# Causal attention as one straight list of steps: diagonal blocks alternate with full blocks, and TensorE's outputs run two steps behind the scores

## The chip, the cores and the metric

The kernel runs on one core of a Trainium2 chip. The metric is device time in microseconds (us). Before the change three runs took 1933.72, 1936.51 and 1945.41 us, so the median is 1936.51 us. The profile is of one more execution, which took 1941.14 us.

## The reference

One transformer layer on x of shape (4, 2048, 256). What matters here is its attention:

```python
q = rope((xn @ Wq.T).reshape(b, n, 16, 16).transpose(0, 2, 1, 3))   # k alike, v without rope
scores = einsum('bhqd,bhkd->bhqk', q, k) / 16 + causal_mask           # -10000 above the diagonal
out = einsum('bhqk,bhkd->bhqd', softmax(scores), v)
x = x + out.transpose(0, 2, 1, 3).reshape(b, n, 256) @ Wo.T + bo
```

There are 4 batches of 2048 tokens and 16 heads of width 16. A layer norm and the projections stand ahead of it, and a mixture of eight experts (two chosen for each token) behind it. The change touches neither.

## The kernel before

The program has three stages one after the other, each a block of its own for all engines: `project` (layer norm, q, k, v, rope), `attend`, and `experts`. A fourth block, `attend_unbounded`, is branched past when the scores are known to be small, as they are here.

`attend` works on **groups**: four heads of one batch, so 4 x 4 = 16 groups. A group's q, k and v lie in SBUF in one of two buffers (`groups[0]`, `groups[1]`). The queries of a group are cut into four **chunks** c = 0 to 3 of 512, the keys into **key blocks** kb of 128. A **step** is one chunk against one key block: chunk c has 4c full blocks and then four **diagonal blocks**, in which the causal mask bites. A group has 4 + 8 + 12 + 16 = 40 steps, 24 full ones and 16 diagonal ones. The t-th diagonal block has only the columns from 128t on: 512, 384, 256 and 128 columns. They are called D1 to D4 here, and the four of one chunk a **diagonal set**; there are 64 sets.

The work of step n, for four heads:

- TensorE, line 728, `scores(m)`: two heads at a time, so m = 2n and 2n + 1, two matmuls each, into one of three score slots of two PSUM banks. `scores(m)` waits until ScalarE's exp m - 3 is done (`probs_ready`), since that one read the slot last.
- ScalarE, line 771: one exp for each m, of 128 x 1024 in a full step and in D1, 128 x 768, 512 and 256 in D2, D3 and D4, from the slot into one of eight `probs` buffers.
- GpSimd (POOL), line 785: in diagonal steps alone, one multiplication by a triangle for each m.
- TensorE, line 744, `outputs(n)`: probs times v for the four heads, added up over the chunk's steps in PSUM bank 6 + c % 2. It waits for the two exps of step n, and for the two masks where step n is diagonal.
- VectorE, lines 801 to 810, once a chunk is complete: copy out of PSUM, spread the sums, reciprocal, multiply. The next user of that PSUM bank waits for the copy.
- SyncE: four stores for each finished chunk; after a group's last chunk it loads the group after next into the freed buffer (13 DMAs).

Before, all engines run a hardware loop of 8 iterations over two groups each; 80 steps are written out in the body. In the body TensorE's order is: scores 0, 1, 2, and then for each n `scores(2n+3)`, `outputs(n-1)`, `scores(2n+4)`. At the end of the body `outputs` of the last step comes by itself, and the next iteration's scores 0, 1, 2 come behind it. The steps are in the order of chunks, full blocks first, then D1 to D4, then the next chunk.

Of the kernel before, what the change touches and what calls it, by code (L numbers as in the profile page):

```python
# [9 lines left out]
ALU = mybir.AluOpType  # L10
# [15 lines left out]
R = 3  # L26
# [6 lines left out]
SCORE_BOUND = 60.0  # L33
WEIGHT_BOUND = 1e6
LEAD = 2


def done(n):

    return n + 1 + LEAD  # L40
# [575 lines left out]
        nc.gpsimd.tensor_tensor(self.cent_s[:], self.cent_n[:], self.cent_half[:], ALU.pow).then_inc(self.cent_rooted, 1)  # L616


def attend(nc, ctx, tri, bounded, bank, parts_dram, v_dram, att_dram, groups, chunks, parts_stored, v_stored, weights,
           weight_sources):  # L620

# [30 lines left out]
    o_stored = [sem(f"b_o_stored{i}") for i in range(2)]  # L652


    steps = [(c, kb) for c in range(NC) for kb in range((c + 1) * TT)]
    GS = len(steps)

    body_steps = [(u, c, kb) for u in range(2) for c, kb in steps]
    SB = len(body_steps)
    on_diagonal = [kb >= c * TT for _, c, kb in body_steps]  # L660
    MB = 2 * sum(on_diagonal)
    last_of_chunk = [kb == (c + 1) * TT - 1 for _, c, kb in body_steps]

    def slot(m):

# [6 lines left out]
    with nc.Block() as block:  # L672
        @block.sync
        def _(sp):
            weights.load(sp, tri_sb, tri, tri_loaded, *weight_sources)
            for u in range(2):

                sp.wait_ge(v_stored[u], 16 * TT * (NCH // 2 + 1))
                sp.wait_ge(parts_stored[u], 16 * 4 * (NCH // 2 + 1))
            with where(sp, bounded, 1):  # L680
                def stores(b, g):
                    for c in range(NC):
                        k = c % 2
                        wait_alone(sp, o_ready, done(b * NG * NC + g * NC + c), passed)
                        for j in range(JH):
                            row = (g * JH + j) * HD
                            sp.dma_start(att_dram[bass.ds(b * NC + c, 1), row:row + HD, :].rearrange("o d t -> (o d) t"),
                                         o_norm[k][j * 2 * HD:j * 2 * HD + HD, :]).then_inc(o_stored[k], 16)

                for u in range(2):  # L690
                    sp.sem_inc(o_stored[u], 16 * JH)
                load_heads(sp, groups[1], parts_dram, v_dram, 0, 1)

                def sequence(b, last):
                    for g in range(NG):
                        stores(b, g)
                        if g + 2 < NG or not last:
                            wait_alone(sp, steps_summed, (b * NG + g + 1) * GS, passed)
                            load_heads(sp, groups[g % 2], parts_dram, v_dram, b + (g + 2) // NG, (g + 2) % NG)
                        if g == NG - 2 and last:  # L700

                            sp.wait_ge(steps_summed, (b * NG + g + 1) * GS)
                            for k in range(2):
                                sp.wait_ge(o_stored[k], 16 * JH * (NG * NC // 2 + 1))
                            for n in range(2):
                                chunks.load(sp, n, n)

                with sp.Fori(0, B - 1) as b:
                    sequence(b, False)
                sequence(B - 1, True)  # L710
                for k in range(2):
                    sp.wait_ge(o_stored[k], 16 * JH * (B * NG * NC // 2 + 1))

        @block.tensor
        def _(pe):
            with where(pe, bounded, 1):
                with pe.Fori(0, B * NG // 2) as i:
                    def scores(m):

                        u, c, kb = body_steps[m // 2]  # L720
                        if m % (2 * GS) == 0:
                            pe.wait_ge(qkv_loaded[u], 16 * LOADS * (i + 1))
                        if m >= 3:
                            pe.wait_ge(probs_ready, i * 2 * SB + m - 2)
                        off = first_column(c, kb)
                        for side in range(SIDES):
                            of = slice(side * ROWS, side * ROWS + R * HD)
                            mm = pe.matmul(slot(m)[:, side, off:CH], k_sb[u][of, m % PAIRS, kb * P:(kb + 1) * P],  # L728
                                           q_sb[u][of, m % PAIRS, c * CH + off:(c + 1) * CH], start=True, stop=True)
                        mm.then_inc(scores_summed, 1)  # L730

                    def outputs(n):

                        u, c, kb = body_steps[n]
                        if on_diagonal[n]:
                            pe.wait_ge(probs_masked, i * MB + 2 * sum(on_diagonal[:n + 1]))
                        else:
                            pe.wait_ge(probs_ready, i * 2 * SB + 2 * n + 2)
                        if kb == 0:

                            pe.wait_ge(o_copied, two_before(i * 2 * NC + u * NC + c))
                        off = first_column(c, kb)
                        for j in range(JH):
                            mm = pe.matmul(bank[2 * HD * j:2 * HD * (j + 1), 6 + c % 2, off:CH], v_sb[u][:, kb, j, :],  # L744
                                           probs[(2 * n + j // 2) % PB][:, j % 2, off:CH],
                                           start=(kb == 0), stop=last_of_chunk[n])
                        mm.then_inc(steps_summed, 1)

                    scores(0)
                    scores(1)  # L750
                    scores(2)
                    for n in range(SB):
                        if n + 1 < SB:
                            scores(2 * n + 3)
                        if n >= 1:
                            outputs(n - 1)
                        if n + 2 < SB:
                            scores(2 * n + 4)
                    outputs(SB - 1)

        @block.scalar
        def _(act):
            with where(act, bounded, 1):
                with act.Fori(0, B * NG // 2) as i:
                    for m in range(2 * SB):
                        u, c, kb = body_steps[m // 2]
                        act.wait_ge(scores_summed, i * 2 * SB + m + 1)
                        if m >= PB:
                            act.wait_ge(steps_summed, i * SB + (m - PB) // 2 + 1)
                        off = first_column(c, kb)  # L770
                        nc.scalar.activation(probs[m % PB][:, :, off:CH], slot(m)[:, :, off:CH], ACT.Exp,  # L771
                                             scale=1.0 / HD).then_inc(probs_ready, 1)

        @block.gpsimd
        def _(pool):
            weights.root(nc, pool)
            with where(pool, bounded, 1):
                pool.wait_ge(tri_loaded, 16)
                with pool.Fori(0, B * NG // 2) as i:
                    for m in range(2 * SB):  # L780
                        u, c, kb = body_steps[m // 2]
                        if on_diagonal[m // 2]:
                            off = first_column(c, kb)
                            pool.wait_ge(probs_ready, i * 2 * SB + m + 1)
                            nc.gpsimd.tensor_tensor(probs[m % PB][:, :, off:off + P], probs[m % PB][:, :, off:off + P],  # L785
                                                    tri_sb[:], ALU.mult).then_inc(probs_masked, 1)

        @block.vector
        def _(dve):
            dve.sem_inc(o_copied, LEAD)  # L790
            dve.sem_inc(o_ready, LEAD)
            weights.prepare(nc, dve)
            with where(dve, bounded, 1):
                with dve.Fori(0, B * NG // 2) as i:
                    for n in range(SB):
                        if not last_of_chunk[n]:
                            continue
                        u, c, _ = body_steps[n]
                        k, q = c % 2, u * NC + c
                        dve.wait_ge(steps_summed, i * SB + n + 1)  # L800
                        nc.vector.tensor_copy(o_sb[k][:], bank[:, 6 + k, :]).then_inc(o_copied, 1)  # L801
                        wait_alone(dve, o_copied, done(i * 2 * NC + q), passed)

                        nc.vector.stream_shuffle(sums[:], o_sb[k][:], [HD + r % HD for r in range(2 * HD)])\
                          .then_inc(norm_step, 1)
                        dve.wait_ge(norm_step, i * 4 * NC + 2 * q + 1)
                        nc.vector.reciprocal(sums[:], sums[:]).then_inc(norm_step, 1)  # L807
                        dve.wait_ge(norm_step, i * 4 * NC + 2 * q + 2)
                        dve.wait_ge(o_stored[k], 16 * JH * (i * NC + q // 2 + 1))
                        nc.vector.tensor_tensor(o_norm[k][:], o_sb[k][:], sums[:], ALU.mult).then_inc(o_ready, 1)  # L810


def attend_unbounded(nc, ctx, causal, bounded, ident_sb, bank, parts_dram, v_dram, att_dram, groups, chunks):
# [687 lines left out]
```

## Time and profile before

| | |
|---|---|
| median of three runs | 1936.51 us (1933.72 to 1945.41) |
| the profiled execution, and its span | 1941.14 us, 1939.2 us |
| attention, first exp to last copy out of PSUM | 262.62 to 1419.02 us of the span |
| TensorE busy | 1727.6 us, 89% of the span |
| ScalarE busy | 1415.7 us, 73%; 1024.7 us of it the 1280 exps |
| VectorE, GpSimd busy | 947.4 us (49%), 758.2 us (39%) |
| mean granted TensorE clock | 0.94 |

Times inside the span are us from the first instruction. PE is TensorE's matmuls, PEld its weight loads, ACT is ScalarE, DVE VectorE, POOL GpSimd, SPq the DMA queue that SyncE fills. A busy PE is not a PE at its peak: matmuls overlap, so the distance from one start to the next is read, not the duration. Consecutive exps overlap too: an exp of 128 x 1024 takes about 1.02 us when it comes alone, and a train of them takes less for each. The clock column has 1.00 for 2.4 GHz and 0.50 for 1.2 GHz. "issue" is a wait that the profile puts down to no other engine.

### The profile page before, as it was taken

What the parts mean: (1) busy time and instruction counts of PE and PEld (TensorE: products, weight loads), DVE (VectorE), ACT (ScalarE), POOL (GpSimd) and SP (SyncE); (2) the same over time, 40 slices, a digit from 0 to 9 for tenths busy, and PEclk for the clock granted to TensorE, in tenths of its full rate; (3) what the DMA queues carried; (4) which work ended last, traced back from release to release, by engine and by line L of the source; (5) the groups of instructions that cost most, each with busy time, mean ns of one, the idle gap of its engine ahead of it and who ended that gap; (6) DMA issues with size and microseconds to landing.
All of it is one profiled execution on the core that took longest, in us unless ns stands there. A gap on an engine that the chain in (4) does not pass through costs nothing. (4 is left out here: it accounts for less than half of the span.)

```text
span 1939.2 us, 37411 instructions
## 1 busy us (share of the span) xinstructions
PE 1727.6 (89%) x11815; PEld 894.4 (46%) x11815; DVE 947.4 (49%) x1737; ACT 1415.7 (73%) x1843; POOL 758.2 (39%) x779
## 2 busy tenths in 40 slices
PE   5787549989989989989989989989938999999998
PEld 4666512323322323323323323323327888888887
DVE  6898623322422422422422322332326787887887
ACT  3444338989979989979979979979935655655653
POOL 2555521422432332332233233233235555555562
PEclk9989868989989989989989979989969999999999
DMA  4888993633632642641651650650110202212101
GB/s 155 271 287 276 256 217 61 96 49 55 96 53 51 96 57 47 99 60 41 99 66 34 99 70 30 99 71 30 55 38 11 66 32 65 65 32 65 53 23 33
DMA packets 105997, 167.70 MB, mean 86 GB/s; under 512 B 10940, under 2 KB 72548, under 8 KB 97380
## 3 DMA queue, kind: packets, MB, share of 16 engines
q1 hardware_dynamic: 105828, 165.57, 39.6%
q8 instruction: 91, 1.49, 0.3%
q14 instruction: 78, 0.64, 0.1%
HBM read 98.41 MB, written 67.11 MB: 85 GB/s over the span
## 5 line engine op out<-in xcount | busy, mean ns | idle before, releaser
L771 ACT ACTIVATE b_probs<-bank 128x1024 f32<-128x1024 f32 (+3 forms) x1280 | 1024.7, 1002 | 105.7 <-PE bank L728 98.7
L785 POOL TENSOR_TENSOR b_probs<-b_probs,b_tri 128x256 f32<-128x256 f32 x512 | 365.9, 744 | 784.1 <-ACT b_probs L771 783.4
L744 PE MATMUL bank<-b_probs,b_v 128*32 128x512 f32 (+3 forms) x5120 | 625.7, 562 | 17.1 <-POOL b_probs L785 17.1
L728 PE MATMUL bank<-b_q,b_k 48*128 48x512 f32 (+3 forms) x2560 | 544.2, 472 | 88.6 <-issue 59.6
L728 PEld LDWEIGHTS bank<-b_q,b_k 48*128 48x128 f32 x2560 | 239.3, 195 | 673.5 <-ACT b_probs L771 581.4
L801 DVE COPY b_o<-bank 128x512 f32<-128x512 f32 x64 | 44.3, 692 | 764.0 <-PE bank L744 762.4
L1283 POOL TENSOR_TENSOR c_hid<-c_hid 128x512 fp32r<-128x512 f32 x128 | 165.3, 1292 | 194.6 <-ACT c_hid L1230 194.4
L1425 DVE SCALAR_TENSOR_TENSOR c_acc<-bank,c_gates,c_acc 128x256 f32<-128x256 f32 x448 | 191.8, 474 | 66.8 <-PE bank L1138 66.8
L807 DVE RECIPROCAL b_sums<-b_sums 128x512 f32<-128x512 f32 x64 | 214.6, 3353 | 2.2
L1227 ACT ACTIVATE c_hid<-bank,c_b 128x512 f32<-128x512 f32 x128 | 88.3, 690 | 168.7 <-PE bank L1127 168.1
L1127 PE MATMUL bank<-c_xnT,c_w 128*128 128x512 f32 x768 | 203.4, 402 | 8.0 <-DVE c_xnT L1325 8.0
L1138 PE MATMUL bank<-c_w,c_hid 128*128 128x256 f32 x1536 | 207.7, 285 | 0.0
L1138 PEld LDWEIGHTS bank<-c_w,c_hid 128*128 128x128 f32 x1536 | 194.2, 188 | 10.2 <-issue 3.1
L744 PEld LDWEIGHTS bank<-b_probs,b_v 128*32 128x32 f32 x5120 | 102.4, 110 | 177.5 <-issue 121.1
L1127 PEld LDWEIGHTS bank<-c_xnT,c_w 128*128 128x128 f32 x768 | 137.1, 190 | 35.1 <-issue 7.1
L326 PE MATMUL bank<-a_xnT,a_w 128*128 128x512 f32 x384 | 105.2, 427 | 29.0 <-DVE a_xnT L474 24.9
L425 POOL TENSOR_TENSOR a_parts<-a_rot,a_parts 128x1024 fp32r<-128x1024 f32 x32 | 76.8, 2402 | 84.0 <-ACT a_parts L375 84.0
L326 PEld LDWEIGHTS bank<-a_xnT,a_w 128*128 128x128 f32 x384 | 76.3, 205 | 47.8 <-DVE a_xnT L474 23.1
L375 ACT CAST a_parts<-a_rot 128x1024 fp32r<-128x1024 f32 x32 | 33.6, 1049 | 76.1 <-DVE a_rot L489 36.1
L1230 ACT CAST c_hid<-c_hid 128x512 fp32r<-128x512 f32 x128 | 79.4, 620 | 4.1
L364 ACT ACTIVATE a_xn<-a_x,a_shift,a_rstd 128x256 f32<-128x256 f32 x64 | 33.2, 590 | 35.7 <-DVE a_shift L468 35.7
L1094 PE MATMUL bank<-c_wo,c_att 128*128 128x256 f32 x384 | 53.2, 290 | 4.2 <-POOL c_att L1272 4.2
(115 smaller groups left out, 1151.2 us busy)
## 6 DMA issues: line engine op xcount, KB each, us to landing
parts_dram<-a_parts SPq DMA_DIRECT2D x64, 512.0 KB, 4.5
b_q<-parts_dram SPq DMA_DIRECT2D x96, 256.0 KB, 9.0
b_k<-parts_dram SPq DMA_DIRECT2D x96, 256.0 KB, 18.2
v_dram<-a_v SPq DMA_DIRECT2D x64, 256.0 KB, 3.0
b_v<-v_dram SPq DMA_DIRECT2D x16, 1024.0 KB, 24.9
a_x<-x SPq DMA_DIRECT2D x16, 512.0 KB, 5.8
att_dram<-b_on SPq DMA_DIRECT2D x256, 32.0 KB, 2.7
c_att_sb<-att_dram SPq DMA_DIRECT2D x16, 512.0 KB, 4.4
```

The costliest lines, as they stand in the source:

```text
L326: mm = pe.matmul(bank[:, 2 + t, :], w[a][:, k, t * P:(t + 1) * P], xnT[u][z][:, k, :], start=(k + i == 0), stop=(k == KD - 1 and i == 2))
L728: mm = pe.matmul(slot(m)[:, side, off:CH], k_sb[u][of, m % PAIRS, kb * P:(kb + 1) * P], q_sb[u][of, m % PAIRS, c * CH + off:(c + 1) * CH], ...
L744: mm = pe.matmul(bank[2 * HD * j:2 * HD * (j + 1), 6 + c % 2, off:CH], v_sb[u][:, kb, j, :], probs[(2 * n + j // 2) % PB][:, j % 2, off:CH ...
L771: nc.scalar.activation(probs[m % PB][:, :, off:CH], slot(m)[:, :, off:CH], ACT.Exp, scale=1.0 / HD).then_inc(probs_ready, 1)
L785: nc.gpsimd.tensor_tensor(probs[m % PB][:, :, off:off + P], probs[m % PB][:, :, off:off + P], tri_sb[:], ALU.mult).then_inc(probs_masked, 1)
L807: nc.vector.reciprocal(sums[:], sums[:]).then_inc(norm_step, 1)
L1127: mm = pe.matmul(bank[:, e % 2, :], w1_sb[a][:, k, e, :], xnT[u][z][:, k, :], start=(k + i == 0), stop=(k == KD - 1 and i == 2))
L1138: mm = pe.matmul(bank[:, Y_BANKS[m % 3], (t % 2) * D:(t % 2 + 1) * D], hid[a][:, e, t * P:(t + 1) * P], w2_sb[z][:, e, :], start=(i == 0), ...
L1227: nc.scalar.activation(hid32[e % HB][:], bank[:, e % 2, :], ACT.Gelu, bias=b1_sb[:, e:e + 1])\
L1230: nc.scalar.copy(hid[0][:, e, :], hid32[e % HB][:]).then_inc(hid_high, 1)
L1283: nc.gpsimd.tensor_tensor(hid[1][:, e, :], hid32[e % HB][:], hid[0][:, e, :].bitcast(F32), ALU.subtract).then_inc(hid_ready, 1)
L1425: ins = nc.vector.scalar_tensor_tensor(out=acc[u][:, t], in0=bank[:, Y_BANKS[m % 3], (t % 2) * D:(t % 2 + 1) * D], scalar=gates[u][:, t, e ...
```

## The change

The loop goes: all 640 steps of all groups are written out, in a new order, with constants in the waits. `step_order` makes the order. Each set's four diagonal blocks alternate with four full blocks of another chunk: chunk 1's with those of chunk 2, chunk 2's and then chunk 0's with those of chunk 3, and chunk 3's with chunk 1 of the next group. Eight of a group's 24 full blocks come in runs of four without diagonal blocks between them. `outputs` runs two steps behind instead of one (`BEHIND`). The two PSUM banks are handed out to whichever chunk begins, and VectorE and SyncE go by the order in which chunks finish. SyncE's first loads for the experts stage come after group 8 instead of group 14.

```diff
+BEHIND = 2
+def step_order():
+    order, ending = [], []
+    def alternate(diagonal, full):
+        for d, f in zip(diagonal, full):
+            order.extend((d, f))
+    for g in range(B * NG):
+        full = [[(g, c, kb) for kb in range(c * TT)] for c in range(NC)]
+        diagonal = [[(g, c, c * TT + t) for t in range(TT)] for c in range(NC)]
+        if ending:
+            alternate(ending, full[1])
+        else:
+            order.extend(full[1])
+        alternate(diagonal[1], full[2])
+        order.extend(full[2][TT:])
+        alternate(diagonal[2], full[3])
+        alternate(diagonal[0], full[3][TT:])
+        order.extend(full[3][2 * TT:])
+        ending = diagonal[3]
+    order.extend(ending)
+    return order
...
+    for n, (g, c, _) in enumerate(steps):
+        if first_of[g, c] == n:
+            k = [x is None or last_of[x] < n for x in holder].index(True)
+            half[g, c] = k
+            freed_by[g, c] = 0 if holder[k] is None else finished.index(holder[k]) + 1
+            holder[k] = (g, c)
...
-                with pe.Fori(0, B * NG // 2) as i:
...
+                    if first_of[g, c] == n and freed_by[g, c]:
+                        pe.wait_ge(o_copied, freed_by[g, c])
...
+                scores(0)
+                scores(1)
+                scores(2)
+                for n in range(len(steps)):
+                    if n + 1 < len(steps):
+                        scores(2 * n + 3)
+                    if n >= BEHIND:
+                        outputs(n - BEHIND)
+                    if n + 2 < len(steps):
+                        scores(2 * n + 4)
+                for n in range(len(steps) - BEHIND, len(steps)):
+                    outputs(n)
...
-                with act.Fori(0, B * NG // 2) as i:
-                    for m in range(2 * SB):
+                for m in range(2 * len(steps)):
...
+                    if last_of[g, c] == group_end[g] and g + 2 < B * NG:
+                        sp.wait_ge(steps_summed, group_end[g] + 1)
+                        load_heads(sp, groups[g % 2], parts_dram, v_dram, (g + 2) // NG, (g + 2) % NG)
+                    if last_of[g, c] == group_end[g] and g == 2 * NG:
+                        for k in range(2):
+                            sp.wait_ge(o_stored[k], 16 * JH * ((z + 1) // 2))
+                        for n in range(2):
+                            chunks.load(sp, n, n)
```

## Rows read from the trace of the kernel before

**Rows 1.** The page, DMA queues that fetch instructions: packets, MB, share of 16 engines.
```profile
q8 instruction: 91, 1.49, 0.3%
q14 instruction: 78, 0.64, 0.1%
```
**Rows 2.** Waits: engine, line, what it waited for, us in total, times, longest.
```profile
PEld bank L728 <- ACT b_probs L771: 581.4, 993, 1.7
ACT b_probs L771 <- PE bank L728: 98.7, 90, 6.0
```
**Rows 3.** Timeline of full blocks: start, us, engine, line, operation, [idle before <- cause].
```profile
303.86 0.73 PE L728 MATMUL bank<-b_q,b_k 48*128 48x512 f32 x4
304.53 1.06 PE L744 MATMUL bank<-b_probs,b_v 128*32 128x512 f32 x8
305.52 0.73 PE L728 MATMUL bank<-b_q,b_k 48*128 48x512 f32 x4
...
353.82 0.91 PE L728 MATMUL bank<-b_q,b_k 48*128 48x512 f32 x4
...
355.65 0.91 PE L728 MATMUL bank<-b_q,b_k 48*128 48x512 f32 x4
```
**Rows 4.** Timeline of chunk 1 of a group and the start of chunk 2.
```profile
349.48 12.45 ACT L771 ACTIVATE b_probs<-bank 128x1024 f32<-128x1024 f32 x16 [0.66 <-PE bank L728]
...
358.83 4.90 POOL L785 TENSOR_TENSOR b_probs<-b_probs,b_tri 128x256 f32<-128x256 f32 x7 [0.18 <-ACT b_probs L771]
...
360.82 0.44 PE L728 MATMUL bank<-b_q,b_k 48*128 48x128 f32 x4
361.19 0.85 PE L744 MATMUL bank<-b_probs,b_v 128*32 128x384 f32 x8
361.97 0.73 PE L728 MATMUL bank<-b_q,b_k 48*128 48x512 f32 x4
362.59 12.94 ACT L771 ACTIVATE b_probs<-bank 128x1024 f32<-128x1024 f32 x14 [0.66 <-PE bank L728]
```
**Rows 5.** Timeline of VectorE: copies of finished chunks, around two ends of the loop body.
```profile
345.65 0.69 DVE L801 COPY b_o<-bank 128x512 f32<-128x512 f32 x1 [21.87 <-PE bank L744]
...
351.48 0.69 DVE L801 COPY b_o<-bank 128x512 f32<-128x512 f32 x1
...
412.48 0.69 DVE L801 COPY b_o<-bank 128x512 f32<-128x512 f32 x1 [21.62 <-PE bank L744]
...
427.63 0.69 DVE L801 COPY b_o<-bank 128x512 f32<-128x512 f32 x1 [9.45 <-PE bank L744]
...
441.05 0.69 DVE L801 COPY b_o<-bank 128x512 f32<-128x512 f32 x1 [7.60 <-PE bank L744]
...
1274.89 0.69 DVE L801 COPY b_o<-bank 128x512 f32<-128x512 f32 x1 [21.63 <-PE bank L744]
...
1290.08 0.69 DVE L801 COPY b_o<-bank 128x512 f32<-128x512 f32 x1 [9.49 <-PE bank L744]
```
**Rows 6.** Timeline behind the first end of the loop body.
```profile
415.65 1.54 PE L728 MATMUL bank<-b_q,b_k 48*128 48x512 f32 x6 [3.24 <-issue]
...
422.06 0.66 ACT L771 ACTIVATE b_probs<-bank 128x256 f32<-128x256 f32 x2 [1.26 <-PE bank L728]
...
424.52 1.94 ACT L771 ACTIVATE b_probs<-bank 128x1024 f32<-128x1024 f32 x2 [1.80 <-PE bank L728]
```
**Rows 7.** Windows: us, busy PE, PEld, DVE, ACT, POOL, granted clock, DMA share, GB/s.
```profile
345.00:352.00 7.00, 6.47 (x60) 2.31 (x58) 6.03 (x6) 6.21 (x10) 5.43 (x8) 1.00 0.00 0
415.00:431.00 16.00, 14.63 (x70) 5.24 (x72) 6.32 (x6) 10.69 (x14) 6.02 (x8) 0.50 0.67 94
262.00:318.00 56.00, 46.32 (x298) 14.64 (x296) 22.34 (x24) 39.94 (x52) 21.91 (x25) 0.77 0.78 147
```
**Rows 8.** Timeline of GpSimd in the first group.
```profile
283.59 10.18 POOL L785 TENSOR_TENSOR b_probs<-b_probs,b_tri 128x256 f32<-128x256 f32 x8 [8.80 <-ACT b_probs L771]
```

More of the change, by code:

```diff
@@ L652, in attend @@
     o_stored = [sem(f"b_o_stored{i}") for i in range(2)]
[L655 to L662, printed above, removed]
+    steps = step_order()
+    first_of, last_of = {}, {}
+    for n, (g, c, kb) in enumerate(steps):
+        first_of.setdefault((g, c), n)
+        last_of[g, c] = n
+    finished = sorted(last_of, key=last_of.get)
+    group_end = [max(last_of[g, c] for c in range(NC)) for g in range(B * NG)]
+    on_diagonal = [kb >= c * TT for _, c, kb in steps]
+    masks_by = [0]
+    for diagonal in on_diagonal:
+        masks_by.append(masks_by[-1] + 2 * diagonal)
+    half, freed_by = {}, {}
+    holder = [None, None]
+    for n, (g, c, _) in enumerate(steps):
[4 more added lines that the diff above has]
+            holder[k] = (g, c)
     def slot(m):
@@ L680, in _ @@
             with where(sp, bounded, 1):
[L681 to L688, printed above, removed]
@@ L690, in _ @@
-                for u in range(2):
-                    sp.sem_inc(o_stored[u], 16 * JH)
-                load_heads(sp, groups[1], parts_dram, v_dram, 0, 1)
[L694 to L706, printed above, removed]
@@ L708, in _ @@
-                with sp.Fori(0, B - 1) as b:
-                    sequence(b, False)
-                sequence(B - 1, True)
+                load_heads(sp, groups[1], parts_dram, v_dram, 0, 1)
+                for z, (g, c) in enumerate(finished):
+                    sp.wait_ge(o_ready, z + 1)
+                    for j in range(JH):
+                        row = (g % NG * JH + j) * HD
+                        sp.dma_start(att_dram[g // NG * NC + c, row:row + HD, :],
+                                     o_norm[z % 2][j * 2 * HD:j * 2 * HD + HD, :]).then_inc(o_stored[z % 2], 16)
+                    if last_of[g, c] == group_end[g] and g + 2 < B * NG:
[6 more added lines that the diff above has]
+                            chunks.load(sp, n, n)
@@ L711, in _ @@
                 for k in range(2):
-                    sp.wait_ge(o_stored[k], 16 * JH * (B * NG * NC // 2 + 1))
+                    sp.wait_ge(o_stored[k], 16 * JH * len(finished) // 2)
         @block.tensor
@@ L716, in _ @@
             with where(pe, bounded, 1):
-                with pe.Fori(0, B * NG // 2) as i:
[L718 to L759, printed above, removed]
@@ new lines, in scores @@
+                def scores(m):
+                    g, c, kb = steps[m // 2]
+                    if m % 2 == 0 and first_of[g, c] == m // 2:
+                        pe.wait_ge(qkv_loaded[g % 2], 16 * LOADS * (g // 2 + 1))
+                    if m >= 3:
+                        pe.wait_ge(probs_ready, m - 2)
+                    off = first_column(c, kb)
+                    for side in range(SIDES):
+                        of = slice(side * ROWS, side * ROWS + R * HD)
+                        mm = pe.matmul(slot(m)[:, side, off:CH], k_sb[g % 2][of, m % PAIRS, kb * P:(kb + 1) * P],
+                                       q_sb[g % 2][of, m % PAIRS, c * CH + off:(c + 1) * CH], start=True, stop=True)
+                    mm.then_inc(scores_summed, 1)
@@ new lines, in outputs @@
+                def outputs(n):
+                    g, c, kb = steps[n]
+                    if on_diagonal[n]:
+                        pe.wait_ge(probs_masked, masks_by[n + 1])
+                    else:
+                        pe.wait_ge(probs_ready, 2 * n + 2)
+                    if first_of[g, c] == n and freed_by[g, c]:
+                        pe.wait_ge(o_copied, freed_by[g, c])
+                    off = first_column(c, kb)
+                    for j in range(JH):
+                        mm = pe.matmul(bank[2 * HD * j:2 * HD * (j + 1), 6 + half[g, c], off:CH], v_sb[g % 2][:, kb, j, :],
+                                       probs[(2 * n + j // 2) % PB][:, j % 2, off:CH],
+                                       start=(first_of[g, c] == n), stop=(last_of[g, c] == n))
+                    mm.then_inc(steps_summed, 1)
@@ L763, in _ @@
             with where(act, bounded, 1):
-                with act.Fori(0, B * NG // 2) as i:
-                    for m in range(2 * SB):
[L766 to L772, printed above, removed]
+                for m in range(2 * len(steps)):
+                    _, c, kb = steps[m // 2]
+                    act.wait_ge(scores_summed, m + 1)
+                    if m >= PB:
+                        act.wait_ge(steps_summed, (m - PB) // 2 + 1)
+                    off = first_column(c, kb)
+                    nc.scalar.activation(probs[m % PB][:, :, off:CH], slot(m)[:, :, off:CH], ACT.Exp,
+                                         scale=1.0 / HD).then_inc(probs_ready, 1)
         @block.gpsimd
@@ L778, in _ @@
                 pool.wait_ge(tri_loaded, 16)
[L779 to L786, printed above, removed]
+                for m in range(2 * len(steps)):
+                    _, c, kb = steps[m // 2]
+                    if on_diagonal[m // 2]:
+                        off = first_column(c, kb)
+                        pool.wait_ge(probs_ready, m + 1)
+                        nc.gpsimd.tensor_tensor(probs[m % PB][:, :, off:off + P], probs[m % PB][:, :, off:off + P],
+                                                tri_sb[:], ALU.mult).then_inc(probs_masked, 1)
@@ L788, in _ @@
         @block.vector
         def _(dve):
-            dve.sem_inc(o_copied, LEAD)
-            dve.sem_inc(o_ready, LEAD)
             weights.prepare(nc, dve)
             with where(dve, bounded, 1):
[L794 to L810, printed above, removed]
@@ new lines, in _ @@
+                for z, (g, c) in enumerate(finished):
+                    k = z % 2
+                    dve.wait_ge(steps_summed, last_of[g, c] + 1)
+                    nc.vector.tensor_copy(o_sb[k][:], bank[:, 6 + half[g, c], :]).then_inc(o_copied, 1)
+                    dve.wait_ge(o_copied, z + 1)
+                    nc.vector.stream_shuffle(sums[:], o_sb[k][:], [HD + r % HD for r in range(2 * HD)]).then_inc(norm_step, 1)
+                    dve.wait_ge(norm_step, 2 * z + 1)
+                    nc.vector.reciprocal(sums[:], sums[:]).then_inc(norm_step, 1)
+                    dve.wait_ge(norm_step, 2 * z + 2)
+                    if z >= 2:
+                        dve.wait_ge(o_stored[k], 16 * JH * (z // 2))
+                    nc.vector.tensor_tensor(o_norm[k][:], o_sb[k][:], sums[:], ALU.mult).then_inc(o_ready, 1)
```

## The prediction

> **What bounds the kernel now.** I read the page first: attention, 1156.4 us from the first exp to the last copy, is most of the span, and nothing outside it is changed but the place of four loads. Then I read the waits. TensorE's weight loads for scores wait for ScalarE 993 times, 581.4 us in all; ScalarE waits for scores 90 times, 98.7 us [rows 2]. So ScalarE sets the pace, and what can be won is the time in which it stands. The timeline of full blocks confirms it: steps come every 1.83 us while ScalarE is behind, so an exp costs 0.917, but where TensorE is free to run its own work is 0.67 for the scores and 0.99 for the outputs, 1.66 a step [rows 3]. TensorE has a tenth of its time to spare there, no more.
>
> ScalarE stands in three places. (a) At each diagonal set: 0.66 us in front of the next chunk [rows 4]. (b) At the seven turns of the loop: warm, chunk 0 is copied 5.83 us behind chunk 3 of the group before; across a turn 15.15 [rows 5]. The reader should see why: TensorE drains, idles 3.24 us, and its clock is then granted at 0.50 for 16 us, in which ScalarE is busy 10.69 [rows 6, 7]. (c) In the first group: ScalarE is busy 39.94 of the first 56 us, with the clock at 0.77 [rows 7] and eight masks taking 10.18 us [rows 8], where seven took 4.90 later [rows 4].
>
> **ScalarE's floor.** A pair of 256-wide exps takes 0.66 with the first at its full latency. A pair of 1024 takes 1.94, which is 1.02 and 0.917, so 0.10 of an exp is hidden in a train [rows 6]; the second 256 therefore adds about 0.28. On a line between 0.28 and 0.917 the exps of 512 and 768 cost 0.49 and 0.70. A diagonal set is then 2 x (0.917 + 0.70 + 0.49 + 0.28) = 4.77 us. Chunk 1, with eight more exps of 0.917, should take 12.1; its distance to the next chunk is 362.59 - 349.48 = 13.11 [rows 4]. So a set loses 1.0 us now: 0.66 is visible, 0.10 is the overlap lost at the restart, the rest is short waits inside the row.
>
> **What the change does, by parts.**
>
> *The loop goes.* Seven turns, from 15.15 to 15.19 us (the first and the last; the smallest is 14.17, the seven add up to 106.2) against 7 x 5.83 = 40.8: 65.4 us. The chunk behind a turn is slow as well, 13.42 in place of 13.11 [rows 4, 5], over the seven 3.5 us in all. Together 69 us. The table loads and the drained pipeline lie inside this. On the Trainium skill, Runtime: NRT & Kernel Launch, section Instruction fetch mechanics: a taken branch out of the fetched window breaks the prefetch, and straight code is streamed; by that rule alone the turns are worth only the stall, 7 x 3.24 = 23 us, and the time would be 46 us above mine. The trace has the slow clock behind the stall too, and I go by the intervals.
>
> *The order at a set.* Where does ScalarE wait now? TensorE's order is `scores(2n+3)`, `outputs(n-2)`, `scores(2n+4)`. Let step n be full, n + 1 diagonal and n + 2 full; then n - 2 is full too. From the end of the first exp of step n, TensorE does one score of the diagonal block, a full `outputs` of 0.99, and then the scores of the full step, whose exp starts 0.62 after they begin (361.97 to 362.59). A score of 128 columns holds TensorE for half of 361.19 - 360.82, that is 0.18 [rows 3, 4]. With D4: 0.18 + 0.99 + 0.62 = 1.79. ScalarE meanwhile has 0.917 + 2 x 0.28, less the overlap of 0.10: 1.37. It waits 0.42. With D3 (a score of 0.23, on a line to the 0.33 of a full one): 1.84 against 1.80, 0.04. With D2, 1.89 against 2.22: no wait. The hand-over from ScalarE to TensorE is in no row; I round 0.46 up to 0.6 for it, in place of 1.0 a set. Of the 0.4 I count 0.35, since the 1.0 was read from one chunk: 64 x 0.35 = 22 us. The unknown, whether TensorE's line-up really is that tight, is bounded by 0 (ScalarE never waits) and by 0.42 in each of the 256 pairs; I take the worked value, which is nearest to the 0.66 seen in front of chunks.
>
> *Outputs two behind.* No instruction is added. It hides the masks: two at 0.70 each [rows 4] end about 1.3 us behind the exps of D4, and the outputs come behind a full step's exps, some 2 us later. A probs buffer is wanted again four steps on, when `outputs` is two behind: `scores(2n+4)` stands behind `outputs(n-2)` anyway. Cost nothing; without that cover it is the wait between TensorE and POOL at a chunk's end.
>
> *PSUM banks and VectorE's chain.* The tightest case is chunk 0 taking over chunk 2's bank one full step, 1.83 us, after its last outputs; the copy needs 0.69 [rows 5]. Chunks finish at least eight steps apart, over 10 us, and VectorE's chain is shorter than the 5.83 us at which chunks finish today. Nothing. SyncE's queue has the same 13 loads per group and 256 stores; a group's data has a group's time, 65 us, to land. The experts' four first loads come earlier, where no one waits for them. Nothing.
>
> *The start.* Full blocks first, at half clock. One cold stretch of 16 us loses 16 - 10.69 = 5.3 [rows 7], and slow masks up to 10.18 - 8 x 0.70 = 4.6 [rows 8], of which two steps of slack hide most. Now 16 us of 56 are lost, some 3 of them to the ordinary waits at the three sets; I take 7 us lost afterwards in place of 13: 6 us gained, bounds 0 and 10.
>
> **Sum.** 69 + 22 + 6 = 97 us. As a check from the other side: a group's 48 exps of full blocks at 0.917 and four sets of 4.77 + 0.6 make 65.5; 16 of them 1048, and 7 at the start, 1055 in place of 1156; the last outputs behind the last exp are the same few us before and after. The profiled execution has 1941.1 (4.6 above the median), so 1844 against it and 1839 against the median: **1842 us**, its own range 1815 to 1868.
>
> **The rivals.**
>
> *ScalarE never waits* (0.08). TensorE has slack in the runs of full blocks and may hold it over. For it: a pair's worth of work on TensorE is no longer than on ScalarE. Against it: only three score slots, each freed by an exp. 1842 - 64 x 0.6 = 1804.
>
> *Every pair waits* (0.10). If the wait of 0.42 stood at all four pairs of a set, a set would lose 1.7: 64 x 1.1 = 70 us more, 1912. Half of that gives 1877. For it: TensorE's own work per set, on lines through the spacings (scores 0.67 to 0.37, outputs 0.99 and 0.78 downwards) [rows 3, 4] 2.1 and 2.7, equals ScalarE's 4.77. Against it: the full partner gives it 0.17 back.
>
> *The straight line isn't fed* (0.06; that is, the loop's stops go but waits for code take their place). 91 and 78 packets of instructions came in before [rows 1]. Bounds: nothing for each, as inside the bodies of 80 steps, and the 3.24 us of a turn for each of the 91, 295 us. It decides at about one microsecond each: 1842 + 91 = 1933, no gain left. Against it: the packets are far more than the first pass through the code would ask for, so the bodies' code is fetched anew as well, and their full steps keep to 1.83 us [rows 3].
>
> *Slower: TensorE loses its clock in the alternating stretches* (0.05). A drop costs 5.3 us [rows 7]; 18 drops eat the 97 us, and one for each set makes 64 x 5.3 = 340, some 2180 us. The place is D3 and D4, where TensorE idles for exps or masks. Against it: at the end of a group the four diagonal blocks stand alone, TensorE is busy 6.47 of 7 us, and the clock is 1.00 [rows 7]. The Trainium skill, TensorE: Matmul & The Clock Gate, section A second HAM failure mode: psum-queue depth-cycling, speaks for it: short idles between groups of matmuls that cycle through PSUM banks made the clock swing. No stretch inside a body shows that here.
>
> **How the numbers follow.** Forecast 0.71, rivals in their order 0.08, 0.10, 0.06 and 0.05. The range 1812 to 1890 takes the forecast with its bounds and the lower half of the second rival (1877 and below); the first, at 1804, lies outside. About 1% is what a measurement of this kernel can tell from no change. Faster by over 1% (below 1917): the forecast, the first rival, most of the second and some of the third, 0.90. Within 1%: 0.04. Slower: the fourth and the worst of the third, 0.06.
>
> **What would show it.** Attention about 1058 us from the first exp to the last copy; no table load but one, no stretch at clock 0.50 between the first group and the end; groups finishing every 65.5 us; ScalarE waiting for scores once a set, about 0.5, in front of the full step behind D4, and hardly behind D3; no mask wait on TensorE. A ScalarE idle that returns at every pair, "issue" waits spread over the stage, or clock 0.50 within it would make the forecast wrong.

## The result, and the profile after

The changed kernel takes 1835.61 us (median of four runs, 1834.14 to 1837.86) against 1938.51 us of four runs of the kernel before on the same chip: a ratio of 0.947, 95% interval 0.944 to 0.950. It is faster by some 103 us; 97 was forecast, with 1842 us. The profiled execution took 1834.14 us with a span of 1832.3. All but about 2 us of the gain lies in attention: from the first exp at 261.85 to the last copy at 1313.66 it takes 1051.8 us in place of 1156.4.

ScalarE now waits for scores 65 times, 25.5 us in all; before it was 98.7 [rows 2]. The waits of the kernel after (engine, line, what it waited for, us, times, longest):

```profile
PEld bank L751 <- ACT b_probs L793: 462.1, 784, 1.7
...
ACT b_probs L793 <- PE bank L751: 25.5, 65, 0.8
```

The timeline of ScalarE after, over one group (80 exps). Each row is a train of exps without a gap; the bracket is the only wait in front of it:

```profile
301.93 12.32 ACT L793 ACTIVATE b_probs<-bank 128x1024 f32<-128x1024 f32 x16 [0.38 <-PE bank L751]
314.63 19.66 ACT L793 ACTIVATE b_probs<-bank 128x1024 f32<-128x1024 f32 x24 [0.38 <-PE bank L751]
334.67 12.32 ACT L793 ACTIVATE b_probs<-bank 128x1024 f32<-128x1024 f32 x16 [0.38 <-PE bank L751]
347.38 19.66 ACT L793 ACTIVATE b_probs<-bank 128x1024 f32<-128x1024 f32 x24 [0.38 <-PE bank L751]
```

There is one wait of 0.38 for each diagonal set, where [rows 4] had 0.66. Eight alternating steps take 12.70 us (314.63 - 301.93), and with four full blocks more 20.04 (334.67 - 314.63). A group has two of each, 65.5 us, as the prediction's check had it.

What TensorE does in front of that wait (timeline after; 334.67 above is the exp that waits):

```profile
332.71 0.50 PE L751 MATMUL bank<-b_q,b_k 48*128 48x128 f32 x4
333.14 1.07 PE L766 MATMUL bank<-b_probs,b_v 128*32 128x512 f32 x8
334.13 0.73 PE L751 MATMUL bank<-b_q,b_k 48*128 48x512 f32 x4
334.79 0.64 PE L766 MATMUL bank<-b_probs,b_v 128*32 128x256 f32 x8
```

The scores of D4, then a full `outputs` of 0.99 us, then the scores of the full step, whose exp starts 0.54 later.

The windows after (us; busy PE, PEld, DVE, ACT, POOL; granted clock; DMA share; GB/s), the first answering to the last of [rows 7]:

```profile
262.00:318.00 56.00, 54.03 (x378) 16.79 (x375) 22.44 (x23) 53.21 (x66) 19.07 (x25) 0.91 0.74 139
320.00:1310.00 990.00, 959.58 (x7256) 310.11 (x7248) 332.40 (x302) 966.61 (x1211) 348.80 (x484) 1.00 0.45 71
```

For 990 us the clock is 1.00, without a break. In the first 56 us ScalarE is busy 53.21 in place of 39.94. The instruction fetches (the page after, answering to [rows 1]) became fewer, not more:

```profile
q8 instruction: 73, 1.20, 0.3%
q14 instruction: 47, 0.39, 0.1%
```

### The profile page after: what moved, and what is told of

Read it like the earlier page. It is cut to its first block and busy times, and to the rows that moved or that the text cites. A ratio compares the mean times of both kernels' runs of the same rounds, so it can differ in the third digit from the quotient of the medians.

```text
span 1832.3 us, 33023 instructions
## 1 busy us (share of the span) xinstructions
PE 1664.3 (91%) x11815; PEld 885.2 (48%) x11815; DVE 944.9 (52%) x1737; ACT 1405.6 (77%) x1836; POOL 763.1 (42%) x779
## 5 line engine op out<-in xcount | busy, mean ns | idle before, releaser
L793 ACT ACTIVATE b_probs<-bank 128x1024 f32<-128x1024 f32 (+3 forms) x1280 | 1023.1, 962 | 26.2 <-PE bank L751 25.5
L806 POOL TENSOR_TENSOR b_probs<-b_probs,b_tri 128x256 f32<-128x256 f32 x512 | 370.4, 740 | 676.7 <-ACT b_probs L793 676.6
L766 PE MATMUL bank<-b_probs,b_v 128*32 128x512 f32 (+3 forms) x5120 | 601.3, 542 | 0.5 <-POOL b_probs L806 0.5
L751 PE MATMUL bank<-b_q,b_k 48*128 48x512 f32 (+3 forms) x2560 | 502.7, 447 | 67.4 <-issue 34.6
L751 PEld LDWEIGHTS bank<-b_q,b_k 48*128 48x128 f32 x2560 | 228.5, 184 | 607.2 <-ACT b_probs L793 462.1
```

The lines of the kernel that those rows point to most:

```text
L751: mm = pe.matmul(slot(m)[:, side, off:CH], k_sb[g % 2][of, m % PAIRS, kb * P:(kb + 1) * P], q_sb[g % 2][of, m % PAIRS, c * CH + off:(c + 1 ...
L766: mm = pe.matmul(bank[2 * HD * j:2 * HD * (j + 1), 6 + half[g, c], off:CH], v_sb[g % 2][:, kb, j, :], probs[(2 * n + j // 2) % PB][:, j % ...
```

## The experiments

The change has three parts: the loop goes, the order of steps is new, and `outputs` runs two behind. The first four of the six kernels take them apart; all times stand against 1939.98 us of the kernel before on their chip, from seven runs.

**One behind.** The changed kernel with one line changed:

```diff
-BEHIND = 2
+BEHIND = 1
```

> The changed kernel with outputs one step behind in place of two; the order of steps stays. Theory A (ScalarE's 0.38 us wait behind each D4 is TensorE's line-up: a score of D4, a full outputs of 0.99, the full scores): with one behind, D3's outputs (0.57) stand in that window in place of a full one, so the wait shrinks to 0.1 to 0.2 and the kernel gains about 64 x 0.36 = 23 us, to 1812. Theory B (two behind is what hides GpSimd's masks): TensorE now waits for masks behind D3 and D4, ScalarE stands again as at the chunk ends before, and the kernel loses 64 x 0.4 = 25 us, to 1860.

Measured: 1808.82 us, ratio 0.933 (0.931 to 0.935). This is 27 us less than the changed kernel. Theory A said 23; theory B fell. The timeline around D4 has D3's `outputs` (0.57 us from start to start) in place of a full one, and ScalarE shows no listed wait behind D4:

```profile
341.77 9.26 ACT L793 ACTIVATE b_probs<-bank 128x1024 f32<-128x1024 f32 x12
...
344.86 0.44 PE L751 MATMUL bank<-b_q,b_k 48*128 48x128 f32 x4
345.23 0.64 PE L766 MATMUL bank<-b_probs,b_v 128*32 128x256 f32 x8
345.80 0.73 PE L751 MATMUL bank<-b_q,b_k 48*128 48x512 f32 x4
346.06 1.43 POOL L806 TENSOR_TENSOR b_probs<-b_probs,b_tri 128x256 f32<-128x256 f32 x2 [1.16 <-ACT b_probs L793]
```

Further on, all the exps that the window from 400 to 440 us shows, 51, stand in one train:

```profile
399.72 40.85 ACT L793 ACTIVATE b_probs<-bank 128x1024 f32<-128x1024 f32 x51
```

ScalarE's waits for scores are down to 1.5 us, both in the first group (waits of this kernel):

```profile
ACT b_probs L793 <- PE bank L751: 1.5, 2, 0.7
```

Not all of the loss is gone. By the copies of finished chunks, eight alternating steps take 12.30 us (380.54 - 368.24) and twelve 19.62, against 12.70 and 20.04 in the changed kernel. That is 0.4 us less for each set, 26 us for the 64 of them, and still 0.2 above the floor of 12.1 that the prediction worked out:

```profile
368.24 0.69 DVE L816 COPY b_o<-bank 128x512 f32<-128x512 f32 x1 [14.04 <-PE bank L766]
...
380.54 0.69 DVE L816 COPY b_o<-bank 128x512 f32<-128x512 f32 x1 [6.20 <-PE bank L766]
...
400.16 0.69 DVE L816 COPY b_o<-bank 128x512 f32<-128x512 f32 x1 [14.03 <-PE bank L766]
```

TensorE waits for GpSimd three times here, 1.4 us in all: once in the first group, and twice in the very last diagonal set, which has no full blocks between its diagonal ones. Everywhere else a full block stands between two diagonal ones, and the masks are done in time one step behind as well.

**Outputs first.** The changed kernel, two behind, with `outputs` moved up by one place:

```diff
-                    if n + 1 < len(steps):
-                        scores(2 * n + 3)
                     if n >= BEHIND:
                         outputs(n - BEHIND)
+                    if n + 1 < len(steps):
+                        scores(2 * n + 3)
```

> The changed kernel with outputs(n-2) put ahead of scores(2n+3) in place of behind it. Theory A (line-up): the full outputs then runs while ScalarE is still in the step before, and behind D4 only the 0.62 from scores to exp remains against 2 x 0.28 less 0.10; the wait falls from 0.38 to about 0.2 or less, 1812 to 1822. Theory C (TensorE's amount of work sets the pace in the alternating stretches, not its order): no change, 1835.

Measured: 1812.71 us, ratio 0.935 (0.933 to 0.937), 23 us less than the changed kernel and within the 1812 to 1822 of theory A. Theory C fell: TensorE does the same work, only earlier. Here too the window from 400 to 440 us shows one train, of 50 exps (timeline of this kernel):

```profile
399.33 40.95 ACT L793 ACTIVATE b_probs<-bank 128x1024 f32<-128x1024 f32 x50
```

**Straight line, old order.** One behind, with

```diff
 def step_order():
-    order, ending = [], []
...
-    return order
+    return [(g, c, kb) for g in range(B * NG) for c in range(NC) for kb in range((c + 1) * TT)]
-BEHIND = 2
+BEHIND = 1
```

> The loop removed alone: straight line, old order of steps, outputs one behind. If the intervals across the seven turns are what the loop costs (69 us with the slow clock behind each): 1938 - 69 = 1869. If a turn costs only its stall of 3.24 us: 1915. If the alternating order is what keeps the clock up: 1938 and stretches at 0.50 remain. The first group should lose as much as before.

Measured: 1875.55 us, ratio 0.967 (0.965 to 0.969): without the loop the kernel is 64 us faster. The clock keeps 1.00 in this old order too (window 320 to 1340 us of this kernel), so it is not the alternation that keeps it up:

```profile
320.00:1340.00 1020.00, 991.98 (x7332) 314.42 (x7332) 334.02 (x305) 976.60 (x1223) 340.48 (x485) 1.00 0.43 69
```

The copies of finished chunks, answering to [rows 5], here across what was a turn of the loop (418.45 to 424.20) and across a place that never was one (351.67 to 357.43):

```profile
351.67 0.69 DVE L795 COPY b_o<-bank 128x512 f32<-128x512 f32 x1 [22.05 <-PE bank L745]
357.43 0.69 DVE L795 COPY b_o<-bank 128x512 f32<-128x512 f32 x1 [0.16 <-PE bank L745]
370.45 0.69 DVE L795 COPY b_o<-bank 128x512 f32<-128x512 f32 x1 [7.43 <-PE bank L745]
...
418.45 0.69 DVE L795 COPY b_o<-bank 128x512 f32<-128x512 f32 x1 [22.05 <-PE bank L745]
424.20 0.69 DVE L795 COPY b_o<-bank 128x512 f32<-128x512 f32 x1 [0.16 <-PE bank L745]
```

Both intervals are 5.75 us to within 0.01. The first group did not lose the same as before: once TensorE stood for VectorE's first copy, which comes only when VectorE has prepared the experts' weights (waits of TensorE in the window 262 to 320):

```profile
PE bank L745 <- DVE b_o L795: 12.5, 1, 12.5
```

Chunk 2 of the first group is copied at 324.04 us, where the kernel before had 317.94. These 6 us are why the loop shows 64 us and not 70. They come of a second difference that this kernel has from the one before. The code that hands out the two PSUM banks gives a chunk the first bank whose chunk has ended. In the old order a chunk begins only when the one before it has ended, so all 64 chunks get the same bank, where the kernel before took two in turn, and chunk 1 has to wait for the copy of chunk 0. Later this costs no listed wait: behind 320 us TensorE waits for no copy.

**Straight line, old order, two behind.** As above, but `BEHIND = 2` stays.

> Straight line, old order of steps, outputs two behind. Theory A (line-up): behind D4 the next chunk's scores now come after D2's outputs (0.78) in place of D3's (0.57), so every set loses 0.2 more than with one behind: about 13 us above the run with one behind, 1882. Theory B (masks): the waits for masks at the chunk ends go, 0.4 a set, 25 us below the run with one behind, 1845.

Measured: 1896.65 us, ratio 0.978 (0.976 to 0.980), 21 us above the run with one behind. Theory A had the direction and said 13; theory B fell a second time. In place of 0.66, ScalarE now waits 0.87 or 1.00 at the end of a chunk. The timeline of ScalarE in this kernel, and behind it the same two places in the straight line of one behind:

```profile
417.84 4.88 ACT L772 ACTIVATE b_probs<-bank 128x1024 f32<-128x1024 f32 x8 [0.87 <-PE bank L730]
423.71 12.37 ACT L772 ACTIVATE b_probs<-bank 128x1024 f32<-128x1024 f32 x16 [1.00 <-PE bank L730]
```

```profile
416.50 5.03 ACT L772 ACTIVATE b_probs<-bank 128x1024 f32<-128x1024 f32 x8 [0.66 <-PE bank L730]
422.20 12.37 ACT L772 ACTIVATE b_probs<-bank 128x1024 f32<-128x1024 f32 x16 [0.66 <-PE bank L730]
```

By the intervals in front of the copies of chunks 0 to 3, a group takes 67.6 us in place of 66.8 (6.21, 13.23, 20.57 and 27.58 against 5.75, 13.03, 20.36 and 27.63), which is 13 us for 16 groups, theory A's sum. The other 8 us are the clock, which dips in this stage: ten chunks are longer than their like, by 0.7 to 1.0 us each and 7.7 together. Across one dip chunk 2 takes 21.28 us (575.98 to 597.26 us) in place of 20.57. The stage, and one dip, in the windows of this kernel:

```profile
320.00:1365.00 1045.00, 1001.59 (x7366) 316.42 (x7358) 338.23 (x305) 981.07 (x1228) 344.03 (x485) 0.98 0.42 67
577.00:581.00 4.00, 4.00 (x22) 0.98 (x22) 3.93 (x3) 3.53 (x5) 0.00 (x0) 0.57 0.99 121
```

**Drained, and drained long.** What makes a turn of the loop cost 9.4 us (15.15 between two copies in [rows 5], 5.75 in the straight line)? The next two kernels are the straight line in the old order, one behind, with TensorE's list cut at the seven places where the loop turned. Times stand against 1939.86 us of the kernel before, from seven runs.

```diff
-                scores(0)
-                scores(1)
-                scores(2)
-                for n in range(len(steps)):
...
+                for first in range(0, len(steps), 80):
+                    end = first + 80
+                    scores(2 * first)
+                    scores(2 * first + 1)
+                    scores(2 * first + 2)
+                    for n in range(first, end):
+                        if n + 1 < end:
+                            scores(2 * n + 3)
+                        if n >= first + 1:
+                            outputs(n - 1)
+                        if n + 2 < end:
+                            scores(2 * n + 4)
+                    outputs(end - 1)
```

Drained long has this besides, ahead of `scores(2 * first)`:

```diff
+                    if first:
+                        pe.wait_ge(norm_step, first // 80 * 16)
```

> The straight line in the old order with one behind, but with TensorE drained at the seven places where the loop turned: the outputs of the last step come by themselves, and only then the next scores 0, 1, 2; no branch and no stall. Theory S (the turn costs mostly its stall of 3.24 us and the slow clock behind it): each drain shows ScalarE standing some 3 us in place of 0.66, the clock stays at 1.00, 7 x 2.5 = 18 us over the straight line's 1875.6: 1893. Theory D (the drain itself, with TensorE waiting for the masks of D3 and D4, is enough to lose the clock): 0.50 for about 16 us behind each, 7 x 9.4 = 66 us: 1941.

> The same with an idle TensorE at the seven places: before scores 0 it waits until VectorE has the reciprocals of the last chunk, about 5 us behind the last outputs (the loop's stall was 3.24); still no branch. Theory S: idling alone brings the clock to 0.50 as at the loop's turns; each place costs the loop's 9.4 and 1.8 more, 7 x 11 = 78 us over 1875.6: 1954. Theory F (the slow clock comes of the branch and the code's refetching, not of idling): the clock stays at 1.00 and a place costs 2.5 + 5, 7 x 7.5 = 53 us: 1928.

Measured: drained 1913.06 us, ratio 0.986 (0.985 to 0.988), which is 37.5 us above the straight line, in the middle between the two theories; drained long 1950.13 us, 1.005 (1.004 to 1.007), 75 us above it, where theory S had 78 and theory F 53. The place of the first cut in the drained kernel (timeline):

```profile
418.46 0.64 PE L745 MATMUL bank<-b_probs,b_v 128*32 128x256 f32 x8 [0.36 <-POOL b_probs L786]
...
419.83 0.43 PE L745 MATMUL bank<-b_probs,b_v 128*32 128x128 f32 x8 [0.73 <-POOL b_probs L786]
...
420.19 0.90 PE L730 MATMUL bank<-b_q,b_k 48*128 48x512 f32 x6
...
420.73 4.33 ACT L773 ACTIVATE b_probs<-bank 128x1024 f32<-128x1024 f32 x6 [2.82 <-PE bank L730]
...
421.81 0.44 PE L730 MATMUL bank<-b_q,b_k 48*128 48x384 f32 x2 [0.72 <-ACT b_probs L773]
...
422.72 0.38 PE L730 MATMUL bank<-b_q,b_k 48*128 48x256 f32 x2 [0.47 <-ACT b_probs L773]
...
423.42 0.58 PE L730 MATMUL bank<-b_q,b_k 48*128 48x256 f32 x2 [0.32 <-ACT b_probs L773]
...
423.94 1.93 PE L745 MATMUL bank<-b_probs,b_v 128*32 128x512 f32 x8
```

TensorE goes on at once, without a stall, and the scores still run at full speed (six in 0.90 us, where [rows 6] had 1.54). It then waits for exps, 0.72, 0.47 and 0.32 us, and three microseconds behind the cut the clock is down: a full `outputs` takes 1.93, where [rows 3] has 1.06. The windows at that place, drained first and then drained long, each from its own kernel:

```profile
423.00:430.00 7.00, 6.68 (x38) 1.93 (x36) 3.08 (x2) 4.02 (x8) 5.12 (x7) 0.51 0.09 21
```

```profile
420.00:441.00 21.00, 15.90 (x76) 5.38 (x80) 9.49 (x9) 11.61 (x15) 5.64 (x8) 0.51 0.69 95
```

So no branch is needed to lose the clock. The chunk interval at this place is 10.79 us drained and 16.88 drained long, against 5.75 uncut and 15.15 with the loop [rows 5]. Of a turn's 9.4 us the drain with its spell of slow clock makes 37.5 / 7 = 5.4; the rest, about 4, is put down to the stall at the branch and the longer slow spell behind it. How these two share the 4 was not tried.

## Why the prediction was right, and where it was not

**The bound and the floor.** Right. ScalarE sets the pace; the chunk intervals after are 12.70 and 20.04, and the check sum of 65.5 us a group came out to the digit. With one behind, where ScalarE hardly stands, they are 12.30 and 19.62, just above the 12.1 worked out as ScalarE's floor for the first.

**The loop, 69 us.** Right: 64 us, 70 without the 6 of the first copy. The intervals across the turns were the right measure. The rule of the Trainium skill (Runtime: NRT & Kernel Launch, section Instruction fetch mechanics), priced by the stall alone, would have left the straight line at 1940 - 23 = 1917; it ran in 1875.55. That straight code is streamed agrees with the trace of the changed kernel: 73 and 47 packets in place of 91 and 78, and no "issue" wait of ScalarE between the first exp and the last.

**The order at a set, 22 us.** The mechanism was right, wait for wait: 0.38 visible behind D4 (0.42 worked out), no listed wait at D3, D2 and D1. The size of the whole came out too: 12.70 - 12.10 = 0.60 for a set. Of this 0.38 is the listed wait, and 0.10 is the overlap that is lost when the exp behind it starts alone. Another 0.10 is lost behind D3 without being listed: the exp of the full step starts there at 331.80, just when D3's last one ends, so it overlaps nothing and takes its whole 1.02. The hand-over from scores to exp is 0.54 in every straight-line kernel, where the loop had 0.62 [rows 4]. A chunk in the old order takes 13.03 in place of 13.11, and the difference is the same 0.08. What changed in those chunks is that the waits have constants in place of register values; that this is the cause was only argued.

**Outputs two behind, "Cost nothing".** Wrong, and this is the step that failed. I weighed what the second step of distance hides (masks) and asked who needs the probs buffers, but not what it puts into TensorE's line at D4: a full `outputs` of 0.99 in place of D3's 0.57. My own sum at the set has that 0.99 in it, as if it came with the order. With one behind the same order takes 1808.82. So the parts are: the loop 64, the new order 67 (1875.55 to 1808.82), two behind -27; together 104. Of the 67 some 47 lie at the sets (a group takes 63.85 us by its copies in place of 66.77), and some 20 in the first 56 us, in which ScalarE is busy 54.27 us in place of 33.83. The total came out because I had booked the order at what the two leave together: 47 less 27 is 20, and 22 was booked. The cover that I named is not needed once a full block lies between two diagonal ones: the masks of D3, started at the pace of ScalarE, are done when TensorE arrives (0.5 us of waits for GpSimd in the trace of the changed kernel, 1.4 us with one behind, none of it between the first group and the last set).

**The start, 6 us.** Too small: ScalarE loses 2.8 of 56 us in place of 16, 13 us gained. The term that was mis-sized is the cold stretch, taken as 16 us that lose 5.3. It ends 10 us behind the first exp, and ScalarE, fed with full blocks, loses 0.8 in it (first row, kernel after). From 272 us on the clock is 1.00 (second row, kernel after), as forecast with its one cold stretch; the kernel before had a second one, from 288 to 300 us (third row, kernel before).

```profile
262.00:272.00 10.00, 9.05 (x34) 2.34 (x30) 0.82 (x2) 9.23 (x10) 1.29 (x2) 0.50 1.01 284
272.00:318.00 46.00, 44.98 (x348) 14.45 (x345) 21.62 (x21) 43.98 (x56) 17.78 (x23) 1.00 0.68 107
```

```profile
288.00:300.00 12.00, 10.16 (x60) 3.35 (x52) 10.61 (x14) 6.37 (x8) 5.77 (x6) 0.51 1.04 126
```

A likely reason that this one is gone is that a chunk's diagonal blocks no longer come one behind the other while VectorE prepares the experts' weights; that was not tried by itself. These 7 us more are about the 6 by which the forecast was too slow.

**PSUM banks, VectorE, SyncE's queue.** Nothing, as forecast, in the changed kernel. The straight line in the old order shows that it wasn't free by nature: there all chunks share one bank, and at the start it came 12.5 us late, since the first chunk was finished before VectorE had time for it.

**The rivals.** ScalarE waits in one pair of four, so neither "never" nor "every pair". Code is fed. The slow clock in the alternating stretches did not come: 1.00 for 990 us. The Trainium skill, page TensorE: Matmul & The Clock Gate, section A second HAM failure mode: psum-queue depth-cycling, tells of short idles between groups of matmuls that cycle through PSUM banks and swing the clock: the trace of the changed kernel doesn't show it. The old order in a straight line with two behind has dips (0.57 in the window above); what brings them there was not tried.

## What to carry to other kernels

When a change says "further behind, so that more is hidden", write down TensorE's list of one period and see which long instruction now stands between the short exps and the next scores; distance that nothing needs can cost more than the wait it covers. Price a loop's turn by the interval across it, not by the stall: here 3.24 us of stall stood in 9.4 us of loss. And split a change with several parts before keeping it: the best kernel here, 1808.82 us, is the change without one of its three parts.

## What was not expected of the hardware

- A drain that leaves TensorE idle 0.36 and 0.73 us between its last outputs (the waits for GpSimd at the first cut, in the drained kernel), and 0.72, 0.47 and 0.32 us in front of the next scores, was followed by a granted clock of 0.51 over 7 us. Chunk ends without the cut kept 1.00 (the straight line in the old order).
- At the loop's turn the slow clock came with the first scores behind the stall; at the drained cut it came some three microseconds behind, when TensorE had been at work again with short waits (1.93 us for `outputs` at 423.94, after six scores in 0.90 at 420.19).
- A hand-over from TensorE's scores to ScalarE's exp takes 0.54 us in the kernels whose waits have constants and 0.62 in the one whose waits are computed in a loop; that the waits are the cause was not tried.
